# Row shifts, value moves and softmax sums by DMA in a two-stage transformer block on eight cores

## The edit

The columns of the residual stream are stored with their halves swapped (the host swaps the halves of `x`, of the weights and of the output), in a tile of 192 columns: columns 0 to 127 are the rows, and columns 64 to 191 are the shifted rows, once three DMAs have copied columns 0 to 63 one row down. This is done after the LSTM stage, after each attention and after the first layer's MLP. Values are copied to `values` once, and the straddling halves go to `v_mid` by DMA. GpSimd takes all 16 norms of a tile in one instruction and scales queries and keys in one. Probabilities stay unscaled: VectorE inverts all 8 sums, a DMA stores them transposed to DRAM, two more read them back, each row broadcast to 64 partitions, and VectorE multiplies the product with the values by them while it takes it out of PSUM. SyncE gets a program of its own in `SLOTS`; every slot and `BANKS` are new.

```diff
-STORED = (1, 0, 3, 2)
-        x1 = per_seq("x1_", [P, NT, C])
-        xb = per_seq("xb", [P, NT, C])
+        stream = per_seq("stream", [P, NT, C + D])
+        straight = [t[:, :, 0:C] for t in stream]
+        shifted = [t[:, :, D:D + C] for t in stream]
+        spread = [[t[:, a, :].rearrange("p (h t) -> p h t", h=4) for a in range(NT)] for t in th]
...
 TensorE
                 def probs_turned(b, l, k):
                     for e in range(2):
-                        scaled = even_scaled[b] if e == 0 else odd_scaled[b]
-                        pe.wait_ge(scaled.sem, scaled.next())
+                        wait_evacuated(made[b, l, f"scores{2 * k + e}"])
-                def shifted(b, l):
...
-                    T.matmul(o[:, :, 0:D], ident[:, :], x1[b][:, :, 0:D], start=True, stop=True)
-                    T.matmul(o[:, :, D:C], down[:, :], x1[b][:, :, D:C], start=True, stop=True)
-                    last = T.matmul(o[0:1, 1, D:C], ident[:, P - 1:P], x1[b][:, 0, D:C], start=True, stop=True)
...
 SyncE
+                def shift_rows(b, l):
+                    sp.wait_ge(res_ready[b].sem, res_ready[b].next())
+                    for a, n in ((0, 112), (112, 15)):
+                        sp.dma_start(stream[b][a + 1:a + n + 1, :, C:C + D], stream[b][a:a + n, :, 0:D])\
+                          .then_inc(rows_moved[b].sem, 16)
+                    sp.dma_start(stream[b][0:1, 1, C:C + D], stream[b][P - 1:P, 0, 0:D]).then_inc(rows_moved[b].sem, 16)
+                def move_values(b, l, t):
+                    use = made[b, l, f"v{t}"][0]
+                    sp.wait_ge(use.free, use.value)
+                    a, o = t * WINDOW, (1 - t) * WINDOW
+                    sp.dma_start(v_mid[b][a:a + WINDOW, :, :], values[b][o:o + WINDOW, t, :, :]).then_inc(v_moved[b].sem, 16)
+                def store_sums(b, l, t):
+                    sp.wait_ge(inverted[b].sem, inverted[b].next())
+                    sp.dma_start(inverse_sums[b, t, :, :].rearrange("h p -> p h"), rsum[b][:, t, :],
+                                 allow_slow_non_contiguous=True).then_inc(sums_stored[t][b].sem, 16)
+                def spread_sums(b, l, t):
+                    sp.wait_ge(sums_stored[t][b].sem, sums_stored[t][b].next(16))
+                    for i in range(2):
+                        sp.dma_start(spread[b][t][i * D:(i + 1) * D, :, :],
+                                     inverse_sums[b, t, i:H:2, :].unsqueeze(0).broadcast_to([D, H // 2, P])).then_inc(sums_spread[t][b].sem, 16)
...
 GpSimd
-                    link(inverse_norms(b, t, 1))
-                    k = rotr[t][:, 1, :, :]
-                    g.tensor_tensor(k, k, rs[b][:, t, 1, :].unsqueeze(2).broadcast_to([P, H, D]), ALU.mult)\
+                    flat = rs[b][:, t, :, :].rearrange("p w h -> p (w h)")
+                    link(g.tensor_tensor(flat, ss[b][:, t, :, :].rearrange("p w h -> p (w h)"), minus_half[:, :], ALU.pow))
+                    qk = rotr[t][:, :, :, :].rearrange("p w h d -> p (w h) d")
+                    g.tensor_tensor(qk, qk, flat.unsqueeze(2).broadcast_to([P, 2 * H, D]), ALU.mult)\
                      .then_inc(rot_ready[b].sem, 1)
-                    inverse_norms(b, t, 0).then_inc(qnorm_ready[b].sem, 1)
-                def scale_odd(b, l, t):
-                    use = made[b, l, f"scores{2 * t + 1}"][0]
-                    pool.wait_ge(use.free, use.value)
-                    odd = rsum[b][:, t, 1:H:2]
-                    link(g.tensor_tensor(odd, odd, minus_one[:, :], ALU.pow))
-                    part = probs[b][t][:, 1:H:2, :]
-                    g.tensor_tensor(part, part, odd.unsqueeze(2).broadcast_to([P, 4, P]), ALU.mult)\
-                     .then_inc(odd_scaled[b].sem, 1)
...
 ScalarE
-                    A.activation(sT[b][0:D, :], tile[0:D, 0:SEQ], ACT.Copy)
-                    A.activation(sT[b][D:C, 1:SEQ], tile[D:C, 0:SEQ - 1], ACT.Copy).then_inc(use.free, 1)
+                    A.activation(sT[b][:, :], wait_full(use)[:, 0:SEQ], ACT.Copy).then_inc(use.free, 1)
...
-                    A.activation(v_mid[b][t * WINDOW:(t + 1) * WINDOW, :, :], src[(1 - t) * WINDOW:(2 - t) * WINDOW, :, :],
-                                 ACT.Copy).then_inc(use.free, 1)
...
-                    "values0": lambda b, l: outputs_T(b, l, 0),
-                    "values1": lambda b, l: outputs_T(b, l, 1),
...
 VectorE
-                    V.scalar_tensor_tensor(nbias[b][:, t, some], smax[b][:, t, some], -1.0, rs[b][:, t, 0, some],
-                                           ALU.mult, ALU.mult).then_inc(max_ready[b].sem, 1)
+                    V.tensor_reduce(nbias[b][:, t, slice(i, H, 2)], tile[:, :].rearrange("p (h t) -> p h t", h=4),
+                                    axis=AXX, op=ALU.max, negate=True).then_inc(max_ready[b].sem, 1)
...
-                def scale_even(b, l, t):
...
-                    V.tensor_tensor(part, part, rsum[b][:, t, 0:H:2].unsqueeze(2).broadcast_to([P, 4, P]), ALU.mult)\
-                     .then_inc(even_scaled[b].sem, 1)
+                def invert_sums(b, l, t):
...
+                    V.reciprocal(rsum[b][:, t, :], rsum[b][:, t, :]).then_inc(inverted[b].sem, 1)
+                def scaled_values(b, l, t):
+                    use = made[b, l, f"values{t}"][0]
+                    dve.wait_ge(sums_spread[t][b].sem, sums_spread[t][b].next(32))
+                    V.tensor_tensor(hT[b, l][:, :, t * P:(t + 1) * P], wait_full(use)[:, :].rearrange("p (h t) -> p h t", h=4),
+                                    spread[b][t], ALU.mult).then_inc(use.free, 1)
...
                 def stats_of_shifted(b, l):
-                    wait_full(made[b, l, "shifted"][0])
-                    stats_of(b, shifted_rows(b, l))
+                    dve.wait_ge(rows_moved[b].sem, moves(l, True))
+                    stats_of(b, shifted[b])
```

More of the change, by code:

```diff
@@ L30 @@
 LAYERS = (1, 2)
-TENSOR, SCALAR, VECTOR, GPSIMD = range(4)
+TENSOR, SCALAR, VECTOR, GPSIMD, SYNC = range(5)
 GATES, LNG, LNB, LG, LB, B1, BI, BF = 0, 40, 44, 48, 50, 52, 64, 65
@@ L40 @@
     "setup": {
[L41 to L46, removed]
+        "picks": (None, None, None, (  0,), None),
+        "masks": (None, None, None, (  2,), None),
+        "scale_weights": (None, (  3,), None, (  4,), None),
+        "scale_tables": (None, None, None, (  5,), None),
@@ L47 @@
+        "split_biases": (None, None, (  2,), None, None),
+        "fold_biases": ((  7,), None, ( 10,), None, None),
     },
     MLSTM: {
[L49 to L53, removed]
@@ L103 @@
-    2: {
-        "layer_in": ((155, 133, 201, 180), (115,  95, 159, 141), None, None),
[18 rows of a table removed]
[L123 to L126, removed]
[3 rows of a table removed]
-        "mlp_down": ((241, 250, 251, 252), None, (204, 217, 219, 221), None),
-        "final_stats": (None, None, (206, 218, 220, 222), ( 84,  85,  86,  87)),
-        "final": (None, None, (208, 223, 225, 224), None),
+        "x_stats": (None, None, (  0,   3,   8,   7), (  1,   3,   7,   6), None),
@@ new lines @@
+        "x_norm": (None, None, (  1,   5,  12,  11), None, None),
+        "x_turn": ((  0,   8,  43,  28), (  0,   5,  24,  14), None, None, None),
+        "gates": ((  1,  10,  52,  33), (  2,   9,  29,  18), (  4,  13,  41,  29), None, None),
+        "heads_q": ((  2,  11,  63,  42), (  1,   8,  34,  20), None, None, None),
+        "gate_bias": ((  4,  12,  58,  38), None, (  6,  14,  44,  30), None, None),
+        "heads_k": ((  3,  16,  66,  30), None, (  9,  15,  50,  32), None, None),
@@ new lines @@
+        "heads_v": (( 27,  21,  68,  47), ( 15,  13,  37,  23), None, None, None),
+        "heads_o": ((  9,  13,  59,  44), (  7,  10,  31,  22), None, None, None),
[9 rows of a table added]
+        "outputs_norm": (None, None, ( 38,  26,  73,  58), None, None),
+        "outputs0": (( 50,  34,  96,  77), ( 28,  16,  58,  42), None, None, None),
+        "outputs1": (( 57,  35,  97,  78), ( 30,  17,  60,  43), None, None, None),
+        "mlstm_project": (( 60,  37,  99,  80), None, ( 46,  31,  81,  64), ( 20,  13,  34,  27), None),
@@ new lines @@
+        "mlstm_residual": (None, None, ( 49,  34,  84,  67), ( 26,  15,  37,  30), None),
+        "mlstm_out": (None, None, ( 57,  36,  89,  71), None, (  1,   0,  13,   4)),
+    },
+    1: {
+        "layer_in": (( 79,  51, 115,  98), ( 44,  25,  74,  59), None, None, None),
[20 rows of a table added]
+        "residual": ((130, 109, 170, 152), None, (113,  90, 154, 135), None, ( 22,  14,  38,  31)),
+        "shifted": (None, None, (116,  99, 159, 139), ( 45,  40,  55,  50), None),
+        "shifted_norm": (None, None, (119, 102, 162, 142), None, None),
+        "mlp_in": ((143, 124, 185, 162), ( 99,  83, 137, 117), None, None, None),
[3 rows of a table added]
+        "mlp_down": ((151, 131, 192, 169), None, (134, 114, 173, 152), None, ( 30,  23,  45,  36)),
+    },
@@ new lines @@
+    2: {
```

(176 more changed lines are left out.)

44 lines of the change are left out of this document (6 added, 38 removed), and 106 rows, old and new, of the table SLOTS.

## The computation

```python
def shift_token(t):                      # the second half of the columns comes from the row before
    t1, t2 = jnp.split(t, 2, axis=-1)
    t2 = jnp.pad(t2, ((0, 0), (1, 0), (0, 0)))[:, :-1]
    return jnp.concatenate([t1, t2], axis=-1)

def _layer(x, wqkv, qs, ksc, wo, lg, lb, w1, b1, w2, b2):
    h = shift_token(x)
    q, k, v = jnp.split(h @ wqkv, 3, axis=-1)          # then split into 8 heads
    q, k = rotary_xpos(l2norm(q) * qs, l2norm(k) * ksc)
    o = local_attention(q, k, v)         # windows of 64, each sees itself and the one before: softmax(8 q k^T) v
    x = x + o @ wo
    h = shift_token(x)
    h = (h - mu) / jnp.sqrt(var + 1e-05) * lg + lb     # mean and variance of the shifted rows
    a, g = jnp.split(h @ w1 + b1, 2, axis=-1)
    return x + (a * gelu(g)) @ w2 + b2
```

## Where the time went without the edit

| | before |
|---|---|
| time, median of 3 runs (lowest to highest) | 319.51 us (319.37 to 319.53) |
| profiled execution: time, span of the slowest core | 319.19 us, 317.5 us |
| spans of the 8 cores | 314.0 to 317.5 us |
| TensorE (PE) busy | 265.2 us, 84% of the span |
| VectorE (DVE) busy | 238.1 us, 75% |
| ScalarE (ACT) busy | 201.5 us, 63% |
| GpSimd (POOL) busy | 198.2 us, 62% |
| chain that ended last, share of the span | DVE 45%, PE 19%, POOL 14%, ACT 10%, issue 8%, DMA 3% |

### Its profile

One profiled execution on the slowest core, in us unless ns is written; L12 is line 12 of the kernel. 1 busy time (PEld: TensorE's weight loads), 2 busy tenths in 40 slices (PEclk: granted clock), 3 DMA queues, 4 the chain that ended last, 5 costly groups with the idle time before them and its releaser, 6 DMA issues.

```text
span 317.5 us, 6918 instructions; the slowest of 8 cores (314.0 to 317.5 us)
## 1 busy us (share of the span) xinstructions
PE 265.2 (84%) x2525; PEld 193.5 (61%) x2528; DVE 238.1 (75%) x561; ACT 201.5 (63%) x548; POOL 198.2 (62%) x242
## 2 busy tenths in 40 slices
PE   0898999898987978599797889896999888679991
PEld 0565565597553636477566558765766667568891
DVE  2697188889889989899678787479538886853586
ACT  1366624783351428998289898965997886964340
POOL 7474111134398159777999899769837999933112
PEclk9997899999997989999799999997999999979997
DMA  6960000000000000000000000000000000000002
GB/s 141 328 220 2 1 2 0 2 1 2 2 0 0 3 0 3 2 0 2 1 2 0 3 1 2 2 1 2 0 3 0 2 0 2 3 1 2 2 0 66
DMA packets 3507, 6.41 MB, mean 20 GB/s; under 512 B 401, under 2 KB 2449, under 8 KB 3346
## 3 DMA queue, kind: packets, MB, share of 16 engines
q1 hardware_dynamic: 3186, 5.42, 5.7%
q10 hardware_dynamic: 288, 0.56, 0.5%
HBM read 5.45 MB, written 0.52 MB: 19 GB/s over the span
## 4 chain that ended last, share of the span: by engine, by line
DVE 45%; PE 19%; POOL 14%; ACT 10%; issue 8%; DMA 3%; DVEq 1%; SPq 0%; POOLq 0%
DVE prod L1176 8%; POOL rs L811 4%; ACT work L949 4%; POOL rotr L804 4%; DVE stats L1025 3%; DVE ss L1179 3%; DVE smax L1197 3%; DMA x_in<-x 3%; PE bank L612 2%; DVE qT L1148 2%; DVE qT L1144 2%; DVE work L1125 2%; PE bank L613 2%; PE bank L624 2%; DVE xb L1038 2%
## 5 line engine op out<-in xcount | busy, mean ns | idle before, releaser
L949 ACT ACTIVATE work<-bank,nbias,rs 128x128 f32<-128x128 f32 x128 | 57.0, 470 | 5.7 <-DVE nbias L1199 5.6
L804 POOL TENSOR_TENSOR rotr<-prod 128x256 f32<-128x256 f32 x64 | 45.6, 735 | 20.5 <-DVEq L1184 18.9
L811 POOL TENSOR_TENSOR rs<-ss,minus_half 128x8 f32<-128x8 f32 x32 | 53.9, 1685 | 2.9 <-POOL rotr L804 2.0
L537 PE MATMUL bank<-wqkv_sb,sT 128*128 128x512 f32 x96 | 49.5, 640 | 4.1 <-ACT sT L914 2.1
L1176 DVE TENSOR_TENSOR prod<-bank,rot 128x1024 f32<-128x1024 f32 x32 | 39.1, 1221 | 11.7 <-ACT sqr L929 4.8
L780 POOL TENSOR_SCALAR veps<-mv 128x2 f32<-128x2 f32 x28 | 6.5, 234 | 45.5 <-DVEq L1032 45.1
L537 PEld LDWEIGHTS bank<-wqkv_sb,sT 128*128 128x128 f32 x96 | 17.6, 203 | 19.8 <-issue 12.9
L929 ACT ACTIVATE sqr<-bank 128x512 f32<-128x512 f32 x32 | 18.9, 605 | 16.1 <-PE bank L537 16.0
L949 ACT ACTIVATION_READ_ACCUMULATOR work<-bank,nbias,rs 128x1 f32 x128 | 27.7, 217 | 0.0
L789 POOL TENSOR_SCALAR_AFFINE_SELECT work<-work 128x512 f32<-128x512 f32 x16 | 10.6, 684 | 27.4 <-ACTq L903 27.4
L1197 DVE TENSOR_REDUCE smax<-bank 128x4 f32<-128x512 f32 x32 | 21.8, 683 | 2.7 <-PE bank L568 2.0
(11 more groups left out here) (151 smaller groups left out, 703.9 us busy)
## 6 DMA issues: line engine op xcount, KB each, us to landing
wqkv_sb<-wqkv_in SPq DMA_DIRECT2D x1, 1536.0 KB, 13.3
work<-w_in SPq DMA_DIRECT2D x1, 682.0 KB, 8.4
x_in<-x SPq DMA_DIRECT2D x4, 128.0 KB, 8.2
mw<-mlstm_w_in ACTq DMA_DIRECT2D x1, 512.0 KB, 8.1
mw<-mlstm_w_in SPq DMA_DIRECT2D x1, 512.0 KB, 7.9
wo_sb<-wo_in SPq DMA_DIRECT2D x1, 512.0 KB, 13.8
out<-x SPq DMA_DIRECT2D x4, 128.0 KB, 1.9
work<-rotary_in SPq DMA_DIRECT2D x1, 384.0 KB, 10.3
```

The costliest lines, as they stand in the source:

```text
L537: T.matmul(use.tile[:, :], sT[b][:, t * P:(t + 1) * P], wqkv_sb[:, l - 1, w * HD:(w + 1) * HD], start=True, stop=True))
L804: g.tensor_tensor(r[:, w, :, a:a + 32], prod[w][:, 0, :, a:a + 32], prod[w][:, 1, :, o:o + 32], ALU.add).then_inc(g_step.sem, 1)
L811: return g.tensor_tensor(rs[b][:, t, w, :], ss[b][:, t, w, :], minus_half[:, 0:H], ALU.pow)
L949: ins = A.activation(probs[b][t][:, h, :], use.tile[:, j * P:(j + 1) * P], ACT.Exp, scale=rs[b][:, t, 0, h:h + 1], bias=nbias[b][:, t, h:h ...
```

## Expected

GpSimd was taken as the limit in the attention stretches only; 319.5 less 10 (GpSimd) less 4 (other engines) plus 3 (row shifts) gave 308.5 us, range 298 to 321 us.

## Measured

Slower: a run takes 47.6% more time than it did.

The changed kernel took 471.53 us (median of 4 runs, 468.22 to 474.74) beside 319.44 us for the kernel before: a ratio of 1.476, with a 95% interval of 1.466 to 1.487. It is slower by 152 us, far outside the range of the prediction.

What follows compares the result with a forecast made beforehand.

Steps and rivals of the forecast that it cites:

- GpSimd, ScalarE, VectorE and TensorE get less work: Attention stretches: GpSimd gives back about 21 us, 10 reaching the end; less work on the other three engines gives 4 us.
- The power of 16 columns: GpSimd's one power per tile of a layer, estimated at about 3.0 us from 0.17 us a column.
- the scaling of 1,024 columns: GpSimd's scaling per tile of a layer, estimated at 2.2 us, twice the earlier scaling.
- A row shift by DMA: About 2 us between residual and statistics or transposition, hidden by other sequences until the last MLPs: 3 us added.
- The sums need 6 to 9 us for both transfers: Two dependent transfers of the sums take 6 to 9 us in all, mostly covered by 5 to 16 VectorE stages.
- The way to be slower that was named: Slow store of 4-byte pieces: VectorE stands 1.5 us at each of 16 scaled products, adding 24 us, about 330 us.
- The pieces' size: The sums' store goes in 1,024 pieces of 4 bytes, for which no measured row had a price.

## Afterwards

### Why the prediction was wrong

The main cause of the slowdown is the store of the inverse softmax sums to DRAM. It is written transposed, as 1,024 pieces of 4 bytes, 16 of them side by side in every 64 bytes, and it took 18.0 us to be reported done (median of the 6 of 16 stores on the slowest core whose landing the trace gives; 13.1 to 18.6 us by core). The same bytes in 128 rows of 32 bytes landed in 1.5 us, and that one edit brought the kernel from 471.5 us to a ratio of 0.982 to the kernel before, some 314 us. The prediction's steps, one by one:

- **GpSimd, ScalarE, VectorE and TensorE get less work: right.** The power of 16 columns was put at 3.0 us and took 2.91, the scaling of 1,024 columns at 2.2 and took 1.91. GpSimd's busy time fell by 27 us (21 were forecast), ScalarE's by 31 (9.5 were counted), VectorE's by 5 (7 were counted). With the two transfers of the sums left out, the kernel took 308.0 us. The prediction's 308.5 us is thus the time of this change with no cost for the sums. That it is so close is partly luck: the parts were off in both directions, and no run shows how much of each reached the end.
- **A row shift by DMA costs about 2 us, is mostly hidden, and adds 3 us: the 2 us were right when the queue is free.** Without the sums' transfers the shifts landed in 2.0 us. They were less hidden than that: VectorE still stood 10.6 us at the statistics of shifted rows, and the shifts' DMAs were 6% of the last chain, some 18 of 308 us. So the 3 us look too small; no run took the shifts out.
- **The sums need 6 to 9 us for both transfers, and the 5 to 16 VectorE stages in between cover that mostly: this is the step that failed.** The cover was there: with the two transfers left out, the stages in between took 5.7 to 22.1 us, 10.1 in the median. The 6 to 9 us were wrong. The only DMA with a price was an ordinary one (1.9 us for 128 KB), and nothing measured stood behind a few microseconds for the small pieces. The store alone took 18.0 us and the read back 6.5, far more than the cover. VectorE then stood 91 us ahead of the scaled products, and TensorE 55 us for their result.
- **The way to be slower that was named, VectorE standing at the scaled products 1.5 us at each of 16 tiles for 330 us, had the right place and the wrong size.** Its 24 us stood on top of 308.5; measured on top of the 308.0 us without the transfers, the loss is 163.5 us, or 10.2 us for each of the 16, and half of the mechanism was missing: the store holds up everything behind it on its queue. With nothing waiting for the store, the kernel still took 466.5 us, and the read backs took 16.2 us. So dropping SyncE's wait alone saves next to nothing; whether later places for the products in VectorE's order would have helped was not tried.
- **The pieces' size was the doubt that was written down, but their neighbourhood is what counts.** The same 1,024 pieces 64 bytes apart landed in 3.5 us and the kernel took 324.3 us; with the rows of pieces 8 KB apart but the pieces still side by side, the store took 75.6 us and the kernel 1,270.3 us.

The Trainium skill, page "DMA: Bandwidth & Descriptors", section "Rules for kernel authors", says that a non-contiguous last dimension becomes one descriptor per element. The trace agrees: 35,202 packets with the transposed store and 20,866 with rows of 32 bytes, a difference of 14,336, which is 16 stores times 896 (1,024 less 128). The same page's section "Queues, rings and completion order" says that a transfer's semaphore write lands only after every earlier write of that DMA engine. The trace agrees: a row shift's last DMA, issued 5.1 us behind a store, landed 13.2 us later, 0.6 us after the read back that waits for that store went out; with the sums' transfers left out the shifts took about 2 us.

TensorE's clock is a consequence. It stood idle behind the sums, and after such idle time its granted clock was 0.50, the 1.2 GHz level (on the changed kernel's slowest core from 377 to 379 us, when it did nothing). Its mean was 0.807 against 0.957 before, and its busy time rose from 265 to 293 us with fewer instructions. With the store in rows of 32 bytes it was 0.958 and 259 us again. The slowest cores before, after and with those rows:

```profile
core 6: 317.5 us, clock 0.957
core 5: 466.3 us, clock 0.807
core 1: 314.4 us, clock 0.958
```

### What to carry to other kernels

A small transfer is not a cheap one: before values go through DRAM, look at how many pieces a store makes and whether many of them lie close together in DRAM, and let the store write contiguous rows. The run with rows of 32 bytes shows the price of the transfer only: its read back was not adapted, so no run shows what a kernel that computes everything would take that way. Time such a trip by itself, from issue to landing, before an order is built on it, because a slow completion also delays all that is issued behind it on the same queue, waited for or not. And when every engine is busy for less time and the span grows, read the chain and the queue's waits first.

### What the runs showed of the hardware

- A store of 4 KB to DRAM took 1.5 us in rows of 32 bytes, 3.5 us in 4-byte pieces 64 bytes apart, 5.3 us 16 bytes apart, 18.0 us side by side, and 75.6 us side by side with each 512-byte row 8 KB from the next. These are medians on the slowest core of each run. In one store of the changed kernel, some 15 of the 17 us pass with the DMA engines idle in the records; in two others, 9 to 10 of 19. That writes close together wait for each other in the memory would fit the first four, but only the landing times are shown: not the mechanism, not the distance from which pieces leave each other alone (64 bytes still cost 2 us more than rows), and not why the 8 KB between rows made it four times worse. Whether the other seven cores add to it was not tried.
- ScalarE's exponential over 128x128 took 376 ns with a bias column alone, and 470 ns before, when it had a scale column too (rows below): 128 of them give 12 of the 31 us that ScalarE lost, which the prediction did not count. The Trainium skill, page "ScalarE: Activation LUTs", section "What ACT_TABLE_LOAD costs", gives about 93 ns for each such column operand; the traces agree with 94.

```profile
L949 ACT ACTIVATE work<-bank,nbias,rs 128x128 f32<-128x128 f32 x128 | 57.0, 470 | 5.7 <-DVE nbias L1199 5.6
L968 ACT ACTIVATE work<-bank,nbias 128x128 f32<-128x128 f32 x128 | 45.2, 376 | 75.9 <-DVE nbias L1209 75.9
```
